# The second FFN's opening is woven into attention's last round

### Which function is being tuned?

```python
x = x + 0.5 * ffn(layernorm(x))
x = x + attn(layernorm(x))      # 16 heads of 128, causal, q/k/v/o with biases
x = x + 0.5 * ffn(layernorm(x)) # the same FFN weights again
...
def ffn(x):                     # E=8 experts, K=2, I=176, J=704, C = ceil(T*K/E*1.25) = 640
    logits = x @ router
    topk_logits, sel = top_k(logits, 2);  cw = softmax(topk_logits)
    pos = running count of earlier choices of the same expert;  valid = pos < C
    buf[e, pos] = x[tok]                                   # rows scattered to their experts
    gate, up = split(buf @ w_up_gate);  out = (silu(gate) * up) @ w_down
    routed[tok] += cw * out[e, pos] * valid
    gate, up = split(x @ shared_w_up_gate)
    return routed + (silu(gate) * up) @ shared_w_down
```

### What does the change do?

One block of engine programs throughout. Both FFNs use the same set of semaphores (`SecondUse`), which GpSimd clears inside attention once four other engines have left the first round (`s_left`, `s_cleared`). The second FFN's tensors get their own places (`plan_in_attention`), so that some of them can be written while attention's are live. In attention's last round each engine does extra steps at the ends of its slots (`pe_then`, `act_then`, `dve_then`, `pool_then`): the loads and splits of the shared weights, layer norm, transposes, logits, choice and slot positions of chunks 0 and 1, moments of chunk 2, and the first three scatters. The extra PSUM tiles take turns in banks 6 and 7 (`EXTRA`). The two first slots of the shared FFN stand among attention's last steps; chunks 2 and 3 follow in slots 2 to 7 of the early part. The order of the remaining slots is `pe_rest_of_early` and its like. In both FFNs the logits are made otherwise: the split router is the moving operand of 16 or 8 columns against the transposed rows as weights, and VectorE adds two halves; before, the router was the stationary operand against 512 columns, ScalarE copied the result, and a second matmul folded it. Cut to its core:

```diff
+def plan_in_attention(arena):
+    return Plan(arena.nc, "f2_", [
+        (arena.early(0, 38464), "sh_up_hi sh_up_lo xn0 xn1 " + ROUTER + " " + COMBINE),
+        (arena.late(), "sh_down_hi hidden_hi"),
+        (arena.late(12288), "silu"),
+        (arena.late(16384), "sh_down_lo hidden_lo prod gathered " + EXPERT_ROWS),
+        (arena.experts(), "raw_wu raw_wd"),
+        (arena.experts(8192), "xn2"),
+        (arena.experts(14976), EXPERT_WEIGHTS),
+        (arena.experts(31360), "xn3 ex_tail")], {"raw_up": "sh_up_lo", "raw_down": "sh_down_lo"})
...
-        def logitsT(c):
-            pe.wait_ge(ln.s_lo, 2 * c + 2)
-            for k in range(KD):
-                for z, m in enumerate((XT.hi, XT.lo)):
-                    ins = nc.tensor.matmul(bank(LTB[c], p=64), RT[:, k, :], m[:, k, c * CHUNK:(c + 1) * CHUNK],
-                                           start=(k == 0 and z == 0), stop=(k == KD - 1 and z == 1))
-            ins.then_inc(s_ltp, 1)
-        def logits(c):
-            pe.wait_ge(s_lt, c + 1)
-            for a in range(CT):
-                at = LGB[c] * CHUNK + a * E
-                ins = nc.tensor.matmul(ps[:, at:at + E], LT[:, c % 2, a * P:(a + 1) * P], C.fold[:], start=True, stop=True)
-            ins.then_inc(s_lgp, 1)
...
+    def pe_logits(pe, c, at, ready):
+        pe.wait_ge(s_rt, 3)
+        for a in range(CT):
+            o = at + a * 2 * E
+            cols = slice(c * CHUNK + a * P, c * CHUNK + (a + 1) * P)
+            for k in range(KD):
+                nc.tensor.matmul(ps[:, o:o + 2 * E], XT.hi[:, k, cols], RT[:, k, :], start=k == 0, stop=False,
+                                 skip_group_check=True)
+                ins = nc.tensor.matmul(ps[:, o:o + E], XT.lo[:, k, cols], RT[:, k, 0:E], start=False, stop=k == KD - 1,
+                                       skip_group_check=True)
+        ins.then_inc(ready, 1)
...
+    def pe_rest_of_early(pe, after):
+        for k in range(2, 2 * NJ):
+            pe_up(pe, k // NJ, k % NJ)
+            if k == 2:
+                pe.wait_ge(s_sd_lo, 3)
+            if k in after:
+                after[k](pe)
+            pe_down(pe, (k - 2) // NJ, (k - 2) % NJ)
...
+    EXTRA = {2: 2, 3: 1, 4: 2, 5: 2, 7: 1}
+    def extras(d, u):
+        return sum(n for s, n in EXTRA.items() if s < u) if isinstance(d, int) and d == NR - 1 else 0
...
+    def extra_tile(s, i=0):
+        return head_tile(NR - 1, s, s == SL - 1) + (1 if s % HG else 1 + CT // 2) + i
+    def last_head():
+        return extra_tile(SL - 1) + EXTRA[SL - 1]
+    TURNED, LOGITS, POSITIONS = {0: (2, 0), 1: (4, 0)}, {0: (3, 0), 1: (5, 0)}, {0: (5, 1), 1: (7, 0)}
+    LGAT, POAT = 7 * CHUNK, 7 * CHUNK + P
+    at_of = lambda m: bank_of(m) * CHUNK
...
-        next_pairs(NG - 1, range(NPAIR - 1))
+        next_pairs(NG - 1, range(NPAIR // 2))
+        sp.wait_ge(s_cleared, 1)
+        sp.wait_ge(s_pr, query_tile(NR - 1) + NQ)
+        then.sync_shared_up(sp)
+        then.sync_router(sp)
+        next_pairs(NG - 1, range(NPAIR // 2, NPAIR - 1))
+        sp.wait_ge(s_sc, SL * (NR - 1) + HG)
+        then.sync_shared_down(sp)
...
+    def pool_then_up(pool, g):
+        for k in range(KD):
+            then.pool_up_lo(pool, KD * g + k, g, k)
+    def pool_then_6(pool):
+        for j in range(3):
+            then.pool_down_lo(pool, j, slice(2 * j, 2 * j + 2))
+        pool.wait_ge(s_pr, value_tile(NR - 1, 1, CT - 1) + 1)
+        then.pool_pads(pool)
+    def pool_then_7(pool):
+        then.ln.root_and_shift(nc.gpsimd, C, 2)
+        then.pool_scatter(pool, 0, range(3))
+    pool_then = {0: lambda pool: then.ln.root_and_shift(nc.gpsimd, C, 0),
+                 1: lambda pool: then.ln.root_and_shift(nc.gpsimd, C, 1),
+                 2: lambda pool: pool_then_up(pool, 0), 3: lambda pool: pool_then_up(pool, 1),
+                 5: lambda pool: pool_then_up(pool, 2), 6: pool_then_6, 7: pool_then_7}
...
+        pool.wait_ge(s_left, 4)
+        pool.sem_clear(first_sems)
+        pool.nop().then_inc(s_cleared, 1)
...
+    def pool_rest_of_then(pool):
+        then.pool_scatter(pool, 0, range(3, TOP_K * CT))
+        then.pool_scatter(pool, 1, range(CT))
+        then.ln.root_and_shift(nc.gpsimd, C, 3)
+        then.pool_scatter(pool, 1, range(CT, TOP_K * CT))
+        then.pool_scatter(pool, 2, range(TOP_K * CT))
+        then.pool_scatter(pool, 3, range(TOP_K * CT))
...
+    def act_turned(act, c):
+        for k in range(KD):
+            m = extra_tile(*TURNED[c]) + k
+            act.wait_ge(s_pr, m + 1)
+            nc.scalar.activation(XT.hi[:, k, c * CHUNK:(c + 1) * CHUNK], bank(bank_of(m)), ACT.Copy).then_inc(s_pr_hi, 1)
+    def act_turned_later(act, c, k):
+        act.wait_ge(then.ln.s_tp, KD * (c - 2) + k + 1)
+        nc.scalar.activation(XT.hi[:, k, c * CHUNK:(c + 1) * CHUNK], bank(PB), ACT.Copy).then_inc(then.ln.s_hi, 1)
+    def act_pass(act, tile):
+        act.wait_ge(s_pr, extra_tile(*tile) + 1)
+        hold(act, s_pr_hi, extra_tile(*tile))
+        act.nop(nofuse=True).then_inc(s_pr_hi, 1)
+    def act_then_up(act, g):
+        for k in range(KD):
+            then.act_up_hi(act, g, k)
+    def act_then_1(act):
+        act.wait_ge(s_cleared, 1)
+        then.act_open(act)
+        then.ln.normalise_act(nc, act, X, 0)
+        act_then_up(act, 0)
+    def act_then_2(act):
+        act_turned(act, 0)
+        act_then_up(act, 1)
+    def act_then_3(act):
+        act_pass(act, LOGITS[0])
+        then.ln.normalise_act(nc, act, X, 1)
+    def act_then_4(act):
+        act_turned(act, 1)
+        act_then_up(act, 2)
+    def act_then_5(act):
+        act_pass(act, LOGITS[1])
+        act_pass(act, POSITIONS[0])
+        for j in range(3):
+            then.act_down_hi(act, slice(2 * j, 2 * j + 2))
+    def act_then_7(act):
+        act_pass(act, POSITIONS[1])
+        then.ln.normalise_act(nc, act, X, 2)
+    act_then = {1: act_then_1, 2: act_then_2, 3: act_then_3, 4: act_then_4, 5: act_then_5, 7: act_then_7}
...
+        then.act_slot(act, 0)
+        m = last_head()
         head(m, bank_of(m), NH - 1, (HG - 1) % 2)
+        then.act_slot(act, 1)
+        act_turned_later(act, 2, 0)
+    def act_rest_of_then(act):
+        then.act_rest_of_early(act, {3: lambda act: then.ln.normalise_act(nc, act, X, 3), 2: lambda act: act_turned_later(act, 2, 1),
+                                     4: lambda act: act_turned_later(act, 3, 0), 5: lambda act: act_turned_later(act, 3, 1)})
...
+        then.dve_slot(dve, 0)
+        m = last_head()
         head(m, bank_of(m), NH - 1, (HG - 1) % 2)
+        then.dve_slot(dve, 1)
         add_y(NW * NR - 1)
+        dve_turned_later(dve, 2, 0)
...
+    def dve_then_0(dve):
+        dve.wait_ge(s_cleared, 1)
+        then.dve_open(dve)
+        dve_then_moments(dve, 0)
+    def dve_then_2(dve):
+        then.dve_router(dve)
+        dve_turned(dve, 0)
+    def dve_then_4(dve):
+        then.dve_count(dve, 0)
+        dve_turned(dve, 1)
+    def dve_then_5(dve):
+        dve_then_choice(dve, 1)
+        dve_then_slots(dve, 0)
+    def dve_then_6(dve):
+        then.dve_count(dve, 1)
+        dve_then_moments(dve, 2)
+    dve_then = {0: dve_then_0, 1: lambda dve: dve_then_moments(dve, 1), 2: dve_then_2,
+                3: lambda dve: dve_then_choice(dve, 0), 4: dve_then_4, 5: dve_then_5, 6: dve_then_6,
+                7: lambda dve: dve_then_slots(dve, 1)}
+    def dve_later_rank(dve, c):
+        dve.wait_ge(then.s_lgp, c - 1)
+        then.dve_choice(dve, c, LGAT)
+        then.dve_count(dve, c)
+    def dve_later_slots(dve, c):
+        dve.wait_ge(then.s_pos, c - 1)
+        then.dve_slots(dve, c, POAT)
+    def dve_later_2(dve):
+        dve_then_moments(dve, 3)
+        dve_turned_later(dve, 2, 1)
+    def dve_later_4(dve):
+        dve_later_slots(dve, 2)
+        dve_turned_later(dve, 3, 0)
+    def dve_rest_of_then(dve):
+        then.dve_rest_of_early(dve, {2: dve_later_2, 3: lambda dve: dve_later_rank(dve, 2), 4: dve_later_4,
+                                     5: lambda dve: dve_turned_later(dve, 3, 1), 6: lambda dve: dve_later_rank(dve, 3),
+                                     7: lambda dve: dve_later_slots(dve, 3)})
...
         n = SL * NR - 1
-        m = head_tile(NR - 1, SL - 1, True)
         transposes(n, (SL - 1) % 2)
+        pe.wait_ge(s_nm, 4 * (n + 1))
+        pe.wait_ge(then.s_su_late, 3 * KD)
+        then.pe_slot(pe, 0)
+        m = last_head()
+        pe.wait_ge(s_pr_lo, extra_tile(SL - 1))
+        outputs(HG - 2, range(CT))
+        head(n, HG - 1, m, bank_of(m))
+        then.pe_slot(pe, 1)
         pe.wait_ge(s_pr_lo, m + 1)
-        outputs(HG - 2, range(CT))
-        head(n, HG - 1, m + 1, bank_of(m + 1))
-        pe.wait_ge(s_pr_lo, m + 2)
         outputs(HG - 1, range(CT))
-    return AttentionParts(sync_early, sync_late, pool_between_experts, pool_between_gathers, pool_main, act_between, act_main,
-                          dve_between, dve_main, pe_between, pe_main)
```

(248 more changed lines are left out.)

477 lines of the change are left out of this document (255 added, 222 removed).

### What did one profiled run look like?

How to read it: one execution, slowest core, us unless ns; L and a number is a source line. 1 busy time by engine, 2 the same in 40 slices (tenths; PEclk the granted TensorE clock), 3 DMA queues, 4 the chain that set the end, 5 groups by cost and what they waited for, 6 DMA issues and landing times. The chain is left out here.

```text
span 1049.4 us, 21782 instructions
## 1 busy us (share of the span) xinstructions
PE 976.3 (93%) x6609; PEld 889.4 (85%) x6609; DVE 696.5 (66%) x1975; ACT 598.1 (57%) x1485; POOL 388.2 (37%) x417
## 2 busy tenths in 40 slices
PE   5997999988999999999999999999999599799996
PEld 4786998887999899889889989989998478699885
DVE  7854554777776776767776766767776686455455
ACT  4334765366766757657657757667677333467531
POOL 4673553763511233112413113322112167233275
PEclk9998999999999999999999999999999789899998
DMA  9427663332001111101101110011010412365434
GB/s 300 144 101 222 180 203 101 89 98 79 31 31 42 41 43 40 60 1 40 62 26 54 40 41 29 31 41 40 0 41 2 109 41 93 100 195 169 123 92 150
DMA packets 84493, 87.28 MB, mean 83 GB/s; under 512 B 15632, under 2 KB 70080, under 8 KB 84416
## 3 DMA queue, kind: packets, MB, share of 16 engines
q1 hardware_dynamic: 67776, 59.17, 18.1%
q0 software_dynamic: 6144, 16.79, 5.0%
q10 hardware_dynamic: 10496, 10.49, 2.8%
HBM read 43.43 MB, written 26.21 MB: 66 GB/s over the span
## 5 line engine op out<-in xcount | busy, mean ns | idle before, releaser
L1335 POOL TENSOR_SCALAR at_weights<-at_weights,at_rsum 128x128 f32<-128x128 f32 (+1 forms) x128 | 96.3, 763 | 421.4 <-DVE at_rsum L1521 421.4
L1402 ACT ACTIVATE at_weights<-at_weights,at_neg_max 128x128 f32<-128x128 f32 (+1 forms) x256 | 113.9, 450 | 4.7 <-DVE at_neg_max L1514 3.8
L1525 DVE SCALAR_TENSOR_TENSOR at_headT_lo<-ps,at_bias,at_headT_hi 128x512 fp32r<-128x512 f32 x64 | 48.1, 751 | 85.5 <-ACT at_headT_hi L1440 85.5
L434 ACT ACTIVATE f_silu<-ps 128x512 f32<-128x512 f32 (+1 forms) x48 | 28.6, 596 | 112.1 <-PE ps L82 110.2
L603 POOL DMA_INDIRECT f_gathered<-expert_out,f_gather_ix_all x64 | 70.0, 1094 | 36.8 <-issue 18.8
L1397 ACT ACTIVATE at_weightsT_hi<-ps 128x384 fp32r<-128x384 f32 x128 | 55.8, 490 | 41.7 <-PE ps L1708 35.3
L80 PE MATMUL ps<-xT_hi,at_wq_hi 128*128 (+1 forms) x256 | 73.1, 285 | 6.8 <-DVE at_k L1525 4.0
L863 DVE TENSOR_TENSOR f_prod<-f_silu,ps 128x320 f32<-128x320 f32 x64 | 31.3, 489 | 66.6 <-PE ps L82 39.7
L80 PE MATMUL ps<-xT_hi,f_sh_up_hi 128*128 128x512 f32 x176 | 73.4, 417 | 2.2 <-DVE f_prod L449 1.3
L80 PE MATMUL ps<-at_wo_hi,at_headT_hi 128*128 128x256 f32 x256 | 73.0, 285 | 2.2 <-DVE at_headT_lo L1525 2.2
L572 POOL DMA_INDIRECT expert_in<-f_xn,f_scatter_ix x64 | 66.5, 1040 | 21.5 <-issue 18.7
(11 more groups left out here) (200 smaller groups left out, 3486.0 us busy)
## 6 DMA issues: line engine op xcount, KB each, us to landing
f_ex_rows<-expert_in SPq DMA_DIRECT2D x16, 640.0 KB, 4.4
expert_out<-f_ex_out ACTq DMA_DIRECT2D x16, 640.0 KB, 4.5
at_xT_pair_hi<-xT_hi SPq DMA_DIRECT2D x16, 512.0 KB, 3.2
at_xT_pair_lo<-xT_lo SPq DMA_DIRECT2D x16, 512.0 KB, 3.9
expert_in<-zeros SPq DMA_DIRECT2D x2, 2560.0 KB, 16.4
f_raw_wu<-in_L_ffn_w_up_gate SPq DMA_DIRECT2D x32, 128.0 KB, 3.1
f_raw_up<-n_L_ffn_shared_w_up_gate SPq DMA_DIRECT2D x8, 320.0 KB, 3.9
x<-in_L_attn_x SPq DMA_DIRECT2D x4, 512.0 KB, 5.7
```

The lines of the kernel that those rows point to most:

```text
L434: nc.scalar.activation(SG[0:m, q % 2, :], bank(2 * (q % 2), p=m), ACT.Silu).then_inc(s_sg, 1)
L1335: nc.gpsimd.tensor_scalar(PR[:, u, 0, cols], PR[:, u, 0, cols], RS[:, u, 0, t:t + 1], None, ALU.mult).then_inc(s_norm[0], 1)
L1402: nc.scalar.activation(PR[:, u, b, cols], PR[:, u, b, cols], ACT.Exp, bias=NM[:, u, b, t:t + 1], scale=-1.0, accum_out=SUM[:, b, t:t + 1]) ...
L1525: nc.vector.scalar_tensor_tensor(out=lo, in0=bank(b), scalar=bias, in1=hi.bitcast(F32), op0=ALU.add, op1=ALU.subtract).then_inc(s_pr_lo, 1)
```

### How fast was the old version?

| | |
|---|---|
| median of 3 runs | 1050.2 us |
| the profiled execution's own time | 1051.15 us |
| its span in the profile | 1049.4 us |
| TensorE matmul busy (PE) | 976.3 us, 93% |
| VectorE (DVE) / ScalarE (ACT) / GpSimd (POOL) busy | 696.5 / 598.1 / 388.2 us |
| mean granted TensorE clock | 0.973 |

### What was predicted before the run?

TensorE was taken to bound the kernel where the change acts, busy 70.50 of 72 us; 20 idle + 8 clock - 3 at the expert - 5 new stalls = 20 us off 1050.2, so 1030 us, range 1019 to 1042.

### What happened to the run time?

About level: a run takes 0.48% less time than it did.

| | before | after |
|---|---|---|
| median | 1048.47 us (10 runs, 1046.63 to 1051.58) | 1044.22 us (10 runs, 1040.79 to 1047.15) |
| ratio | | 0.9952, 95% interval 0.9937 to 0.9967 |
| profiled execution's own time / span | 1051.15 / 1049.4 us | 1047.15 / 1045.4 us |

The change is worth 4.3 us; 20 us had been forecast, and the time lies outside the forecast range. The profiled execution of after is the slowest of its ten, so its trace shows more trouble than the median has.

A forecast was written before the change was run, and what follows sets the result against it.

The forecast's parts named there:

- the old waits at the boundary: TensorE's 8.4 us wait for the first normalised rows and 5.1 us lost ahead of the first expert, targeted for removal.
- the new stalls: Attention's last round: VectorE's results release TensorE's banks, so 5 us of added stalls were taken off the gain.
- the gain from the clock: Boundary and first expert: work done at low clock, 0.70 over 17.95 and 10.37 us, was estimated to cost some 8 us.
- nearly full: VectorE in attention's last round, busy 49.66 of 72 us, was to take some 20 us more.
- The idle time over the boundary: Removable TensorE idle: 10.05 us in 818 to 846, then 2.2, 6.6 about the first expert, 1.5 in the tail; about 20.
- less 3 at the expert: Gap at the first expert: most scatters still follow attention's end, so 3 us of the gap was left.
- TensorE's own work was only moved: What TensorE itself must do was expected to be only moved by the change.
- The new logits form: Second FFN's logits on TensorE: the new form was expected to cost about as much as the old.

### Why was the prediction wrong?

The forecast was 1030 us (1019 to 1042), the measured time 1044.22. The direction was right, and the old waits at the boundary went as forecast; the cost of the new stalls was sized far too small, and the gain from the clock did not come.

- **Main cause: a new stall at attention's tail.** The forecast took 5 us of new stalls in the last round from VectorE, from its busy share (49.66 of 72 us, with some 20 us to be added, so nearly full). It did not become nearly full: up to the end of the long wait VectorE was busy 58.2 of 79 us. Measured in the trace of the changed kernel: 4.5 us in four short waits in slots 1 to 4, which is what was forecast, and 6.3 us more in one wait at the round's end. This term was mis-sized: 10.8 us in place of 5, with half clock behind. The 6.3 us come from 5.6 us of routing and layer-norm steps that VectorE runs in one piece ahead of the last head's masks, 2.2 us of which are a tiny cast drawn out while GpSimd splits weights and clears buffers. With GpSimd's work held until the count was done the kernel took 1039.55 us; with the block divided and put where VectorE waited anyway, 1037.05; with both, 1035.20, which is 9 us less than the changed kernel. In the traces 6.1 of these 9 us lie between the round's start and the experts, 4.7 of them less idle time and 2.0 less time lost at low clock; the other 2.9 lie where the edits change nothing, and stay unexplained. Busy share says how much work fits into a round, not whether it fits at the place where it is put; the last slots have no later projection work for TensorE to go on with.
- **The clock gave nothing back.** The forecast had some 8 us returning; 0.4 did. Time lost at low clock, as busy time times what the granted clock lacks: before, 6.3 us from 820 to 860 and 3.7 us behind the first expert's rows; after, 3.7 us from 825 to 840, behind the new hole, 1.7 us at each of two falls inside the last round (790 to 795 and 815 to 820), and 2.5 us behind the expert's gap: 9.6 us against 10. Much of the low clock had moved with the hole. The Trainium skill ("TensorE: Matmul & The Clock Gate", "What's actually happening") says that the gate sets TensorE's clock by how busy it has been of late; at the tail the trace agrees, 0.50 behind 6.3 us without work. At 790 and 815 the granted clock fell while the windows show TensorE busy 5.00 of 5 us, and what brought it down there stays open.
- **The idle time over the boundary.** 20 us were to go, less 3 at the expert. This held nearly: the 13.6 us of idle time left in the changed kernel hold the 10.8 us of new waits, so of the old 18.9 about 16 went. The waits of 8.4 us for the normalised rows and 5.1 us for the expert's rows did go, the latter as the scatters end at about 890 instead of 898 us. Behind the first transposes 0.9 us came back, in the wait for the transposed rows (2.4 us instead of 1.5). Idle time from the last round's start to the experts went from 18.9 to 13.6 us only, since the new waits stand against it; with the stall mended it is 8.9 us. TensorE's own work was only moved, as forecast: 132.2 and 131.8 us busy. In these two traces the kernel behind the experts' start took 1.7 us longer than before, which no run explains.
- **The new logits form.** It was taken to cost about as much as the old, and it does: a chunk's 16 narrow matmuls take 1.8 us; the old four wide ones took 0.9 us and the eight folding ones about 0.9. Leaving out 12 of 16 for the two chunks in the last round, on top of both mends, gave 1036.14 us, no gain within the intervals. Its one trace is 3.4 us shorter up to the experts, mostly by the clock, so their price in that round stays open.

Of the forecast gain of 20 us about 14 are there once the tail is mended (1035.20 against 1049.54). The clock falls short by about as much as is missing: by the same count the trace of that kernel still lost 7.6 us at low clock, 2.4 less than before where 8 were forecast. No run isolated this.

The warning stood in the trace of before. This is the same kind of step on VectorE there, and GpSimd's line beside it:

```profile
843.70 3.36 DVE L754 TENSOR_TENSOR f_chosen<-f_onehot 128x32 bf16<-128x32 f32 x1
```

```profile
843.50 3.52 POOL L98 TENSOR_TENSOR f_sh_down_lo<-f_raw_down,f_sh_down_hi 128x1536 fp32r<-128x1536 f32 x1 [2.80 <-ACT f_sh_down_hi L614]
```

The step takes 0.20 us in the chunk before it (at 841.16) and ends here at 847.06, with GpSimd at 847.02. A mean over the group (984 ns) hides this. The Trainium skill ("SBUF — State Buffer", "Who interferes with whom") says that VectorE and GpSimd share one pair of ports as an exclusive lock, that VectorE needs it in its two-port modes and, against a GpSimd instruction that reads SBUF, for instructions with two SBUF inputs, and that whichever issues first keeps it for the whole instruction while the other is blocked. This step has two SBUF inputs, and its 3.36 us agree with that. The changed kernel's cast, 2.37 us long, waited too, and took 0.16 us once GpSimd was held back, but it waited for more than one GpSimd instruction (below).

### What carries over to other kernels?

When work is woven into a busy stretch, place it by the idle gaps of the engine's own timeline (here VectorE's 1.7 and 3.4 us ahead of the head steps of the last two slots), not by the engine's busy share, and keep blocks short where the next product of another engine hangs on them, above all in the last slots, where there is nothing else to run. Keep GpSimd's elementwise work off the times at which VectorE does small steps that others wait for: a semaphore that lets GpSimd start after them brought the kernel from about 1044 to 1039.6 us. Count on clock given back by a closed hole only where no new hole opens: here 0.4 of 8 us came.

### What did the runs show of the hardware?

- A VectorE step of 0.17 us took 2.37 us and ended 0.03 us behind GpSimd's last of six back-to-back instructions. It began at about the start of the third split, and the three instructions behind that split were memsets, about 1.1 us together, so it did not get its turn when the split ended. In the run with VectorE's order alone a step begun 0.1 us after the start of the first split took 1.23 us and ended with that split (a split takes some 1.26 us): there VectorE did get its turn between two splits.
- The granted clock fell to 0.50 for some 3.4 us twice within the last round though TensorE was shown busy throughout. Windows of 1 us of the changed kernel:

```profile
789.00:790.00 1.00, 1.00 (x12) 1.00 (x10) 0.04 (x1) 0.84 (x2) 1.00 (x2) 1.00 0.08 16
790.00:791.00 1.00, 1.00 (x11) 1.00 (x11) 0.71 (x1) 0.00 (x0) 1.00 (x2) 1.00 0.00 0
791.00:792.00 1.00, 1.00 (x8) 1.00 (x8) 0.68 (x6) 0.94 (x2) 0.55 (x1) 0.72 0.00 0
792.00:793.00 1.00, 1.00 (x6) 1.00 (x6) 0.90 (x12) 1.00 (x3) 0.00 (x0) 0.50 0.00 0
```

The two levels are 1.00 (2.4 GHz) and 0.50 (1.2 GHz). Just before, TensorE had issued 16 narrow logits matmuls (788.98 to 790.73), and some us earlier it had waited 1.4 and 1.2 us. The same bursts at 856 and 871 us were followed by no fall, and with the bursts cut to 4 matmuls the first fall vanished and the second did not. The cause stays open.
